# Counting edges by narrow one-hots, degrees from a histogram, and tanh sums in a later pass of a graph network

### What is the reference?

```python
edge_index = jnp.stack([src, dst])
h = relu(layernorm(x)); x = x + L0(h, edge_index, edge_attr_32, ...)   # messages: x[src], edge_attr -> 256 -> gelu -> 128, summed by dst
h = relu(layernorm(x)); x = x + L1(h, ..., src, dst, edge_type_460)    # two rounds, sums by dst
h = relu(layernorm(x)); x = x + L2(h, edge_attr_8, ..., src, dst)
h = relu(layernorm(x)); x = x + L3(h, edge_index, ...)                 # two rounds, sums by src

# L1: the degree by destination
deg = segment_sum(ones, dst, n); norm = where(deg > 0, 1 / maximum(deg, 1), 0)
# L2: one tanh per edge, summed by destination, then a softmax
e_type_tanh = tanh(edge_types @ w_attn)                # 8 -> 1
e_type_w = segment_sum(e_type_tanh, dst, N) / N
beta = softmax(e_type_w, axis=1)
h_agg = beta * segment_sum(h[src], dst, N)
# L3: the degree by source
deg = clip(segment_sum(ones_like(row), row, n), 1.0)   # row is src
```

### What does the change do?

- The count by block is made from two narrow one-hots, 8 wide for the high digit and 16 wide for the low digit of the block number. By destination they are made for 112 columns with one instruction each, by source for 8. TensorE multiplies them (8 columns at once) and sums in PSUM; the diagonal parts are the counts, which `plan` takes out and `spread_counts` copies to all partitions.
- The tanh chunks get buffers of their own, and their weights come first.
- The degree by destination comes from a histogram, block by place in the block, made in the ranking by destination with one more set of one-hots and 8 small products a turn.
- The sum of tanh moves from the message pass to pass 3 and the softmax after it, and pass 5 sums only ones.
- The four fields of a record are copied at once.
- The 480 late placements stay in SBUF, and are issued as 240, 100 and 140 at the ends of the message pass, pass 2 and pass 3.

```diff
+LATER_PARTS = {2: 240, 3: 100, 4: 140}
...
+HI, LO = 8, 16
...
             # sync
-            for k, v in enumerate((los_i, dst_i)):
-                sp.dma_start(later_d[k], v[:, NOW + BESIDE:C]).then_inc(later_parked, 16)
...
-            sp.wait_ge(node_sums_in_psum, 1)
-            for k, v in enumerate((later_rows, later_loads)):
-                sp.dma_start(v, later_d[k]).then_inc(later_back, 16)
...
             # gpsimd
             message_pass()
-            pool.wait_ge(later_back, 32)
-            for c in range(LATER):
-                place(later_rows, later_loads, c, scattered_later)
+            placed_later = 0
             for n in range(2, 7):
+                for _ in range(LATER_PARTS.get(n, 0)):
+                    place(later_rows, later_loads, placed_later, scattered_later)
+                    placed_later += 1
                 all_stored(pool, n)
...
             # tensor: the counts
-            def counts(g, i, rows):
-                for h in range(2):
-                    pe.wait_ge(onehots_ready, 2 * CT * g + 2 * i + h + 1)
-                    mm(pair[g][:, 512 * h:512 * h + 512], ones_b[:, :], rows[h], start=isinstance(i, int) and i == 0, stop=False, skip_group_check=True).then_inc(counted, 1)
+            def count_columns(g, hi, lo, first):
+                return mm(pair[g][0:W * HI, 0:W * LO], hi, lo, start=first, stop=False, skip_group_check=True)
+
+            def counts_by_destination(q):
+                pe.wait_ge(onehots_ready, q + 1)
+                for r in range(CE8 // W):
+                    last = count_columns(0, cols(hi_d[q % 2], r, W * HI), cols(lo_d[q % 2], r, W * LO), q + r == 0)
+                last.then_inc(counted, 1)
+
+            def counts_by_source(i, k):
+                pe.wait_ge(onehots_ready, NE8 + i + 1)
+                count_columns(1, hi_s[k], lo_s[k], isinstance(i, int) and i == 0).then_inc(counted, 1)
+
+            def spread_counts(g):
+                pe.wait_ge(diagonals_ready, g + 1)
                 for h in range(2):
+                    for s in range(2):
+                        last = mm(pair[g][:, 512 * h:512 * h + 512], ones_b[0:W * HI, :], part[s][0:W * HI, 512 * h:512 * h + 512], start=s == 0, stop=s == 1)
+                last.then_inc(counts_spread, 1)
...
             # tensor: ranks, the histogram of degrees
+                    if g == 0:
+                        for h in range(2):
+                            pe.wait_ge(placed_onehots, 2 * i + h + 1)
+                            for c in range(4):
+                                first = isinstance(i, int) and i + h + c == 0
+                                last = mm(pair[3][:, 512:512 + P], cols(oh[h], c), cols(oh_l[h], c), start=first, stop=False, skip_group_check=True)
+                            last.then_inc(placed, 1)
...
             # tensor: passes
-                            wait(pe, tile_sums_ready, u - 1)
+                            wait(pe, tile_sums_ready, (2 * TT if n == 5 else 0) + u - 1)
                             for c in range(4):
-                                last = mm(pair[2 + h][:, 2 * c:2 * c + 2], cols(sel_p[s], c), pairs[:, bass.ds((u * 4 + c) * 2, 2)], start=True, stop=True)
+                                weights = tanh_t[:, bass.ds(u * 4 + c, 1)] if n == 3 else ones_f[:, :]
+                                last = mm(pair[2 + h][:, c:c + 1], cols(sel_p[s], c), weights, start=True, stop=True)
...
             # tensor: the message pass
-            def turn_features(q, b, t, k, features=True, totals=True):
+            def turn_features(q, b, t, k):
                 wait(pe, eaT_ready, q - 1)
...
-                if totals:
-                    for c in range(4):
-                        at = 512 * b + 2 * P + 2 * c
-                        last = mm(pair[3][:, at:at + 2], cols(sel[b], c), pairs[:, bass.ds(((q - 4) * 4 + c) * 2, 2)], start=True, stop=True)
                 last.then_inc(eaT_in_psum, 1)
...
             sum_edges(2 * TT - 1, 1)
-            turn_features(2 * TT + 3, 1, None, None, False, True)
-            node_totals(0)
...
                 loop(pe, HALF, stage23, peel_first=True)
-                passes(n + 1)
+                passes(n + 1, n == 2)
+                if n == 2:
+                    node_totals(0)
...
             # vector
+            def narrow_onehots(to, width, ids, n):
+                numbers = iota_b[:, 0:width].rearrange("p (a h) -> p a h", a=1).to_broadcast([P, n, width])
+                each = ids.rearrange("p (c a) -> p c a", a=1).to_broadcast([P, n, width])
+                return v.tensor_tensor(to.rearrange("p (c h) -> p c h", h=width), numbers, each, ALU.is_equal)
...
+            def count_destinations(q):
+                wait(dve, counted, q - 1)
+                at = slice(q * CE8, (q + 1) * CE8)
+                narrow_onehots(hi_d[q % 2], HI, dst_hi[:, at], CE8)
+                narrow_onehots(lo_d[q % 2], LO, dst_lo[:, at], CE8).then_inc(onehots_ready, 1)
+
+            def count_sources(i, k):
+                dve.wait_ge(counted, NE8 + i - 1)
+                narrow_onehots(hi_s[k], HI, src_hi[:, bass.ds(i * W, W)], W)
+                narrow_onehots(lo_s[k], LO, src_lo[:, bass.ds(i * W, W)], W).then_inc(onehots_ready, 1)
...
             # vector: plan
-                dve.wait_ge(counted, 2 * CT * (g + 1))
+                dve.wait_ge(counted, NE8 + g * CT)
+                rows = W * HI
+                whole = base_i[0:rows, 0:W * LO]
+                byte = base_i[0:rows, W * LO:2 * W * LO]
+                straight(v.tensor_copy(whole, pair[g][0:rows, 0:W * LO]))
+                diagonal = ident_b[0:rows, 0:rows].rearrange("p (k h a) -> p k h a", h=HI, a=1).to_broadcast([rows, W, HI, LO])
+                for s, bits in enumerate((0xFF, 0xFF00)):
+                    straight(v.tensor_scalar(byte, whole, bits, None, ALU.bitwise_and))
+                    as_b = ping[s].bitcast(BF16)[0:rows, 0:W * LO]
+                    straight(v.tensor_copy(as_b, byte))
+                    each = as_b.rearrange("p (k a l) -> p k a l", a=1, l=LO).to_broadcast([rows, W, HI, LO])
+                    v.tensor_tensor(part[s][0:rows, :].rearrange("p (k h l) -> p k h l", h=HI, l=LO), each, diagonal, ALU.mult).then_inc(diagonal_parts, 1)
+                dve.wait_ge(diagonal_parts, 2 * (g + 1))
+                dve.sem_inc(diagonals_ready)
+                dve.wait_ge(counts_spread, g + 1)
                 straight(v.tensor_copy(cnt, pair[g][:, :]))
...
             # vector: ranks by destination
+                if g == 0:
+                    for h in range(2):
+                        onehot(oh_l[h], h, i, lod).then_inc(placed_onehots, 1)
...
-                    for w, field in fields:
-                        last = v.tensor_copy(pv[:, :, w].bitcast(field.dtype), field[:, bass.ds(i * W, W)])
-                    link(last)
+                    link(v.tensor_copy(pv[:, :, 0:4], fields[:, bass.ds(i * W, W), :]))
                     dve.sem_inc(payload_ready)
-                    count(1, i, blk_s, oh_s)
+                    count_sources(i, k)
...
             # vector: the start
             for q in range(NE8):
-                lo, hi = q * CT // NE8, (q + 1) * CT // NE8
-                if q == 0:
-                    count(0, 0, blk_d, oh)
-                with dve.Fori(max(lo, 1), hi) as i:
-                    count(0, i, blk_d, oh)
-                if q == 0:
-                    dve.wait_ge(edges_in, 16 * 6)
-                    places(src_i, blk_s, los)
-                    straight(v.scalar_tensor_tensor(out=dst_i, in0=dst_i, scalar=256.0, in1=los, op0=ALU.mult, op1=ALU.add))
-                    centre_weights()
+                count_destinations(q)
                 tanh_sums(q)
+            places(dst_i, blk_d, lod)
+            dve.wait_ge(edges_in, 16 * 6)
+            high_and_low(src_i, src_hi, src_lo)
+            places(src_i, blk_s, los)
...
                 tiles(n + 1, off)
+                if n == 2:
+                    node_totals(0, off)
+                    softmax_weights()
```

More of the change, by code:

```diff
@@ L78, in build @@
         loc = sb("loc", [P, T])
-        pairs = sb("pairs", [P, 2 * T])
+        tanh_t = sb("tanh_t", [P, T])
+        ones_f = sb("ones_f", [P, 1])
+        LATER = C - NOW - BESIDE
+        later_s = sb("later_s", [P, 2 * LATER], I32)
+        later_rows, later_loads = (later_s[:, k * LATER:(k + 1) * LATER] for k in range(2))
         offsets = sb("offsets", [64, T], I32)
@@ L117, in acc_view @@
             return acc[:, at:at + n]
-        src_i, ety_i, blk_d, lod, tanh_c, dst_i, blk_s, los = (acc_view(k * C, C) for k in range(8))
-        src_i, dst_i, ety_i = (v.bitcast(I32) for v in (src_i, dst_i, ety_i))
+        src_f, lod, ety_f, tanh_c, blk_d, dst_i, blk_s, los = (acc_view(k * C, C) for k in range(8))
+        src_i, dst_i, ety_i = (v.bitcast(I32) for v in (src_f, dst_i, ety_f))
+        fields = acc_view(0, 4 * C).rearrange("p (w c) -> p c w", w=4)
```

(132 more changed lines are left out.)

121 lines of the change are left out of this document (51 added, 70 removed).

### What did one profiled run look like?

One profiled execution on the slowest core, in us unless ns is written; L12 is line 12 of the kernel. 1 busy time (PEld: TensorE's weight loads), 2 busy tenths in 40 slices (PEclk: granted clock), 3 DMA queues, 4 the chain that ended last, 5 costly groups with the idle time before them and its releaser, 6 DMA issues. The chain is left out here.

```text
span 18303.1 us, 261803 instructions
## 1 busy us (share of the span) xinstructions
PE 10683.7 (58%) x54494; PEld 8139.0 (44%) x54522; DVE 11116.4 (61%) x41063; ACT 2536.5 (14%) x6425; POOL 12585.5 (69%) x13124
## 2 busy tenths in 40 slices
PE   5333355699999617888844443344435777644444
PEld 1111011588888614555543333333335666643333
DVE  8777799688888776777644444644435444344444
ACT  0000000244444303444400000000000000000000
POOL 0777767677777677777657776477764777757775
PEclk9555555799999859999955555555555555555555
DMA  2111111233333311221322223222232222222224
GB/s 100 37 37 37 40 41 38 57 88 88 88 88 88 62 34 44 50 50 50 47 64 52 52 53 57 78 52 53 52 51 67 53 52 53 51 57 52 53 52 69
DMA packets 913152, 1046.36 MB, mean 57 GB/s; under 512 B 451168, under 2 KB 720872, under 8 KB 910178
## 3 DMA queue, kind: packets, MB, share of 16 engines
q0 software_dynamic: 446464, 793.91, 19.1%
q1 hardware_dynamic: 464162, 243.54, 5.0%
q10 hardware_dynamic: 2240, 6.40, 0.1%
HBM read 909.60 MB, written 133.35 MB: 57 GB/s over the span
## 5 line engine op out<-in xcount | busy, mean ns | idle before, releaser
L928 PE MATMUL pair<-work 128*128 128x128 f32 x16640 | 3887.8, 408 | 4495.9 <-DMA work<-h_rows,idx 2150.7
L1458 DVE TENSOR_TENSOR acc<-acc,pair 128x128 f32 (+1 forms) x9984 | 3301.0, 331 | 4862.1 <-PE pair L928 3561.2
L656 POOL DMA_INDIRECT work<-h_rows,idx x4992 | 4740.4, 950 | 2022.7 <-issue 1271.0
L928 PEld LDWEIGHTS pair<-work 128*128 128x128 f32 x16640 | 3366.7, 300 | 4871.3 <-issue 4049.4
L1447 DVE TENSOR_SCALAR work<-consts,loc 128x128 f32<-128x128 f32 x8320 | 1870.8, 301 | 857.1 <-DVE acc L1458 855.3
L622 POOL DMA_INDIRECT rec_d<-work,small x1568 | 1518.1, 968 | 897.7 <-issue 863.9
L642 POOL DMA_INDIRECT work<-tab_p,idx x1664 | 1610.2, 968 | 719.3 <-issue 471.8
L656 POOL DMA_INDIRECT work<-l3a_rows,idx x1664 | 1576.6, 948 | 758.8 <-issue 390.1
L656 POOL DMA_INDIRECT work<-l3b_rows,idx x1664 | 1576.3, 947 | 606.1 <-issue 389.8
L1209 DVE TENSOR_SCALAR work<-cbf,acc 128x128 bf16<-128x128 bf16 x6272 | 1122.1, 269 | 158.8 <-DVE work L1291 63.2
L963 PE MATMUL pair<-work,rel 128*128 128x512 bf16 x4992 | 1149.7, 380 | 0.0
(11 more groups left out here) (231 smaller groups left out, 14296.7 us busy)
## 6 DMA issues: line engine op xcount, KB each, us to landing
work<-h_rows,idx POOLq DMA_INDIRECT x4992, 2.5
rec_d<-acc SPq DMA_DIRECT2D x8, 3762.0 KB, 38.2
acc<-rec_d SPq DMA_DIRECT2D x13, 2304.0 KB
work<-rec_d SPq DMA_DIRECT2D x208, 144.0 KB
work<-tab_p,idx POOLq DMA_INDIRECT x1664
work<-l3a_rows,idx POOLq DMA_INDIRECT x1664, 2.5
work<-l3b_rows,idx POOLq DMA_INDIRECT x1664, 2.5
rec_d<-work,small POOLq DMA_INDIRECT x1568
```

The costliest lines, as they stand in the source:

```text
L656: pool.indirect_dma_start(out=ring_128[:, slot, :], out_offset=None, in_=TABLES[n][:, :], in_offset=bass.IndirectOffsetOnAxis(ap=idx[:, t: ...
L928: last = mm(pair[h][:, at + c * P:at + (c + 1) * P], ring_128[:, slot + c, :], cols(sel_p[s], c), start=True, stop=True)
L1458: return v.tensor_tensor(dst, dst, srcv, ALU.add)
```

### What were the times without the change?

| what | before |
|---|---|
| median of 3 runs | 18300.83 us (18297.3 to 18304.54) |
| profiled execution | 18304.85 us, span 18303.1 us |
| TensorE (PE) busy | 10683.7 us, 58% |
| VectorE (DVE) busy | 11116.4 us, 61% |
| ScalarE (ACT) busy | 2536.5 us, 14% |
| GpSimd (POOL) busy | 12585.5 us, 69% |
| mean granted TensorE clock | 0.665 of full speed |
| DMA | 1046.36 MB, mean 57 GB/s |

### What was predicted before the run?

Bounds were VectorE at the start, TensorE then GpSimd in the message pass, and GpSimd's placements before the next pass. Terms -155+8-185-65+28-8 = -377 gave 17,924 us, predicted as 17,920, range 17,820 to 18,040.

### What happened to the run time?

The edit saved 1.7% of the run time.

The kernel after takes 17989.27 us (median of 4 runs, 17984.52 to 17991.41) against 18302.69 us for the kernel before in the same comparison (18297.3 to 18309.63): a ratio of 0.9827, 95% interval 0.9811 to 0.9843. The profiled execution has a span of 17988.1 us and a mean granted TensorE clock of 0.659. The change gains 313 us, 1.7%; 17,920 us with a range of 17,820 to 18,040 had been forecast, so the time lies inside the range, 69 us above its middle.

What follows compares the result with a forecast made beforehand.

Steps and rivals of the forecast that it cites:

- the gain at the start: Before the first scatter: narrow one-hots replace VectorE's 1568 full ones, scatters start near 245 instead of 401 us, minus 155.
- the estimate of everything else up to the first scatter: At the start: fills, tanh products, weights and a plan lengthened by some 10 us, within scatters starting near 245 us.
- The step that failed: Message pass: TensorE bounds it; without eight small matmuls per turn GpSimd becomes the bound, 6.42 us with gaps, minus 185.
- a need of 6.13 us a turn: Message pass: VectorE's claimed need per turn, below the 6.31 us of GpSimd's four gathers and a placement.
- The gap between the message pass and pass 2: Between these passes: halving the 480 placements and dropping node totals and the reload saves about 65 us.
- That GpSimd held the gathers there: Between message pass and next pass: the 480 placements hold GpSimd until 6929.9 us.
- the sorts: Sorting stretch: GpSimd's scatters already hide the second count; the second plan's addition costs plus 8 us.
- stage 3: After the third pass: totals return, with one transposed set instead of two and the softmax, plus 28 us.
- the totals by source: Totals of the fifth pass: they shrink by 8 us.
- The way to a slower end: Message pass: TensorE's granted clock falls to 0.50, 2.5 us more per turn, kernel 19,150 us; slower given 0.05.

### Why the prediction held, and which term was wrong

The kernel after came out inside the forecast range by luck: two errors, one term too small and one too large, cancelled in part. With the gain at the start as small as forecast, the kernel would have taken some 60 us more, about 18,050 us, and missed the range of 17,820 to 18,040.

The main cause of the gain is the count by destination at the start. The prediction said that VectorE alone held up the first scatter, with 1568 one-hots of 128 numbers. That was right: with these put back alone, the kernel took 18227 us instead of 17989, which is 238 of the 313 us, and the first scatter moved from 186.5 back to 410.6 us. The term was too small, 155 us against a measured 215. The narrow one-hots cost what had been estimated (42.3 us for 14 pairs, 3 us each); what was too large was the estimate of everything else up to the first scatter, 245 - 42 = 203 us, where 186.5 - 42.3 = 144 us were enough. The saving is in the width: 24 instead of 128 numbers for an edge. The busy time per number fell only from 274.5 us / (1568 x 128) = 1.37 ns to 42.3 us / (14 x 2688) = 1.12 ns, although the instructions fell from 1568 to 28.

The step that failed is the one on the message pass (416 turns of four tiles): that TensorE bound it, that taking eight small products out of each turn would hand the bound to GpSimd, and that 185 us would come of it. The pass became 29 us shorter. VectorE set the turn before and after the change. With one addition of VectorE left out (four instructions, 1.68 us of each turn), the kernel before fell by 187 us, to a turn of 6.36 us, with the small products still in it; so TensorE had room for them. The kernel after fell by 156 us with the same cut, to the same 6.36 us, and then GpSimd was full. With a fifth of GpSimd's issues taken out instead, the turn of 6.76 us did not move. Without the small products the turn became only 0.06 us shorter (6.83 to 6.76). Both VectorE's busy time and its idle time in a turn fell by 0.03 us; what made them shorter was not looked into.

The error was in how the windows were read. TensorE was busy 143.3 and VectorE 133.8 of 150 us. The prediction took the busier one for the bound and the other's difference to 150 as room, and so gave VectorE a need of 6.13 us a turn, its busy time. But VectorE's missing 16 us of 150 were not room: its longest wait between 4000 and 5500 us, 116.4 of 1500 us, was for its own earlier instruction, and no other engine stood among its waits. This time between dependent instructions belongs to the need, which makes it the whole turn. TensorE, on the other hand, did wait for VectorE, 67.0 of 1500 us, and its busy time overstated its need: the same 42 products a turn showed as 6.52 us in the kernel before and as 6.35 us with VectorE's addition left out. The eight small products, 2.0 us by their durations, took only 0.6 us off TensorE's busy time in a turn when they went. The Trainium skill, page "Perfetto Trace Analysis", section "Identifying the Most-Contended Engine", has VectorE judged by its busy share, and TensorE by the work that it does and the busy share of its weight loads, not by that of its matmuls. The trace agrees: between 4000 and 5500 us of the kernel before, VectorE was busy 1340.3 us and TensorE's weight loading 1284.4 us, though its matmuls show 1433.0. The busy times alone would not have named GpSimd, though: in the kernel after with the addition left out VectorE was busy 1202.2 us of that stretch, TensorE's weight loading 1194.5 and GpSimd only 1141.0, yet GpSimd was the full one, since 357 us of issue time stood between its instructions.

The gap between the message pass and pass 2 was forecast to shrink by 65 us and shrank by 103.5, of which pass 2 took 19.6 back: 84 net. With all 480 late placements back in this gap it was 665.5 us long, so 55 us of the 103.5 came from moving placements out of it; the other 48 came from dropping the reload, for which GpSimd had stood 50.8 us in the kernel before. The whole time with all placements back there was only 4.5 us longer, within the spread, so what moving them is worth in the end is not shown. That GpSimd held the gathers there, as the prediction said, holds for the kernel before. With 240 placements there GpSimd has none left for the last 200 us and more before the gathers of pass 2 and waits for the stores of the node work, 276.8 us in one wait. VectorE is the busiest engine of that work and TensorE waits for it (202.4 us between 6300 and 6600 us), so VectorE's node work seems to set the gap now; no run tested it. Windows of the kernel after (start:end, length, busy us and instructions of PE, PEld, DVE, ACT and POOL, granted clock, DMA share, GB/s):

```profile
6278.00:6378.00 100.00, 23.51 (x147) 22.95 (x147) 69.28 (x139) 9.71 (x8) 23.73 (x24) 0.60 0.10 28
6378.00:6478.00 100.00, 15.08 (x98) 14.71 (x98) 76.12 (x157) 8.05 (x7) 0.00 (x0) 0.57 0.13 37
6478.00:6578.00 100.00, 19.65 (x140) 19.11 (x140) 77.02 (x155) 8.05 (x7) 0.00 (x0) 0.60 0.11 31
```

The small terms, for which the prediction gave no working, came out as forecast in sign and about in size: +5 for +8 in the sorts, +16 for +28 in stage 3, -10 for -8 at the totals by source. The way to a slower end, a lower granted clock in the message pass, did not come about: TensorE's busy share fell to 131 of 150 us and the granted clock stayed at 1.00 (2.4 GHz). The 2.5 us a turn that this was to cost were therefore not put to the test. Against the stages of the two traces the forecast gain was 60 us too small at the start, 19 too small in the gap with pass 2, some 15 too small in the rest and 156 too large in the message pass: 62 us net, which with the rounding of the forecast and the spread of the runs are the 69 us.

### What carries over to other kernels?

In a stretch where two engines are each some 90% busy, look at what ends the idle time of each: here the engine that waited only for its own earlier instructions was full at a busy share of 89%, and the one that waited for it, at 96%, was not the bound. Before taking work off an engine, cut a piece of work from the other by itself; one run that leaves out an addition answered here what the windows could not. A count by one-hot over many classes can be split into a high and a low digit whose products TensorE forms; the gain counts only where VectorE's one-hots lie on the path, as at the start here and not inside the sort: there GpSimd's scatters set the pace, and those of the first sort, beside which the count by source ran, took 2013 us before and 2019 us after.

### What was not expected of the hardware?

Cutting 1.68 us of VectorE work out of a turn brought two kernels with different TensorE work to the same turn, 6.36 us, which is five indirect DMAs of GpSimd at 1.27 us from start to start. In the kernel after with the addition left out a gather took 1.27 us of that, with rows of 1 KB, and a placement 1.30 us, with 4 bytes a row. The gathers of passes 3 to 6 came at nearly the same pace (1.25 to 1.26 us, 2089 to 2097 us for 1664 in the kernel after). In the kernel after, a single placement of 4 bytes to each row took 13.85 us during stage 2, and the first gather of pass 3 took 6.75 us. GpSimd's timeline there (start and duration in us):

```profile
8811.53 13.85 POOL L645 DMA_INDIRECT rec_s<-later_s  x1 [0.30 <-issue]
...
8947.94 6.75 POOL L670 DMA_INDIRECT work<-h_rows,idx  x1 [16.45 <-DMA h_rows<-work]
```

The long placement did not delay pass 3, since GpSimd still waited 16.45 us for the stores of stage 2 before that gather. What held the placement and the gather was not looked into.
